# Pairing the rounds of two decoder stages: four streams of 256 tokens in step instead of two, and the last stage's result buffers waited for one by one

**Profile.** One profiled execution on the slowest core, in us unless ns is written; L12 is line 12 of the kernel. 1 busy time (PEld: TensorE's weight loads), 2 busy tenths in 40 slices (PEclk: granted clock), 3 DMA queues, 4 the chain that ended last, 5 costly groups with the idle time before them and its releaser, 6 DMA issues.

```text
span 1621.6 us, 27079 instructions
## 1 busy us (share of the span) xinstructions
PE 1108.1 (68%) x10287; PEld 894.2 (55%) x10287; DVE 964.6 (59%) x2664; ACT 531.6 (33%) x1141; POOL 434.1 (27%) x571
## 2 busy tenths in 40 slices
PE   4626436769676876686545448758889899897562
PEld 2615315446464664476434347747677677685452
DVE  6594976666656546523665511159697796886511
ACT  2535433445433433332210125402513315024021
POOL 2020200332213323302311620076152241441203
PEclk7556566889777777788765669979999999898576
DMA  9000100000000002064000238710000000001053
GB/s 301 15 13 1 33 1 2 7 1 8 1 2 7 1 25 81 4 214 160 23 7 1 98 97 269 231 27 18 18 1 2 8 2 8 1 27 79 20 136 79
DMA packets 66287, 82.22 MB, mean 51 GB/s; under 512 B 17704, under 2 KB 53232, under 8 KB 65904
## 3 DMA queue, kind: packets, MB, share of 16 engines
q1 hardware_dynamic: 62064, 72.09, 14.4%
q0 software_dynamic: 4096, 8.40, 1.8%
HBM read 65.13 MB, written 15.34 MB: 50 GB/s over the span
## 4 chain that ended last, share of the span: by engine, by line
PE 47%; DVE 27%; ACT 7%; POOL 7%; DMA 6%; issue 5%; SPq 0%; DVEq 0%; POOLq 0%; ACTq 0%
PE psum L496 39%; PE psum L500 8%; DMA region_a<-e_dram 4%; DVE stats L1401 3%; POOL rstd L2268 2%; DVE soft L1787 2%; ACT mT L1094 2%; DVE mx L1790 2%; DVE region_b L2000 1%; DVE mv L1405 1%; ACT L1084 1%; POOL sorted_dram L2379 1%; ACT t_b L1110 1%; POOL soft L2314 1%; POOL sorted_dram L2427 1%
## 5 line engine op out<-in xcount | busy, mean ns | idle before, releaser
L496 PE MATMUL psum<-xnT,wd 128*128 128x256 f32 x608 | 167.6, 428 | 6.0 <-DVE soft L1787 4.5
L1084 ACT ACTIVATE soft<-soft 128x512 f32<-128x512 f32 (+1 forms) x146 | 88.8, 608 | 199.0 <-POOL soft L2314 174.9
L2266 POOL TENSOR_TENSOR veps<-mv,eps 128x2 f32<-128x2 f32 (+1 forms) x92 | 19.3, 210 | 484.1 <-DVE mv L1405 483.3
L500 PE MATMUL psum<-consts,xn 128*128 128x128 f32 x128 | 38.8, 404 | 160.8 <-DVE xn L1411 160.2
L2314 POOL TENSOR_TENSOR soft<-soft,mx 128x512 f32<-128x512 f32 x96 | 100.0, 1043 | 176.6 <-DVE mx L1790 176.6
L496 PEld LDWEIGHTS psum<-xnT,wd 128*128 128x128 f32 x608 | 124.2, 214 | 29.8 <-DVE soft L1787 8.1
L1088 ACT ACTIVATE probsT<-psum 128x512 f32<-128x512 f32 (+1 forms) x170 | 90.1, 559 | 93.4 <-PE psum L500 84.2
L500 PE MATMUL psum<-consts,soft 128*128 128x128 f32 (+1 forms) x568 | 92.3, 289 | 40.8 <-DVE soft L1606 14.9
L500 PEld LDWEIGHTS psum<-consts,xn 128*128 128x128 f32 x128 | 21.9, 171 | 176.7 <-issue 166.9
L496 PE MATMUL psum<-mT,t_b 128*64 128x256 f32 (+1 forms) x960 | 96.9, 342 | 12.3 <-ACT t_b L1110 12.2
L496 PE MATMUL psum<-wd,xnT 128*64 128x64 f32 (+5 forms) x672 | 92.1, 356 | 18.3 <-DVE xnT L1855 18.2
(11 more groups left out here) (385 smaller groups left out, 2527.3 us busy)
## 6 DMA issues: line engine op xcount, KB each, us to landing
region_a<-e_dram SPq DMA_DIRECT2D x39, 514.0 KB, 4.8
region_a<-e_dram SPq DMA_DIRECT2D x19, 768.0 KB, 6.0
wd<-wd_dram SPq DMA_DIRECT2D x1, 4454.0 KB, 24.1
region_b<-e_dram SPq DMA_DIRECT2D x1, 4096.0 KB, 13.6
ctxT<-ctxT_dram SPq DMA_DIRECT2D x15, 256.0 KB, 2.7
y_sorted_dram<-region_b SPq DMA_DIRECT2D x58, 64.0 KB, 4.6
region_b<-sorted_dram SPq DMA_DIRECT2D x13, 256.0 KB, 3.6
sorted_dram<-hpad SPq DMA_DIRECT2D x1, 3072.0 KB, 13.3
```

What stands on the lines that cost most here:

```text
L496: return nc.tensor.matmul(o, l, r, start=start, stop=stop)
L500: return nc.tensor.transpose(o, i, ident[0:n, 0:n])
L1084: own.did(nc.scalar.activation(o, i, f, **k), sig_)
L2266: own.did(G.tensor_tensor(W.veps[:, :], W.mv[:, :, 1], eps_c[:, 0:W.T], ALU.add))
```

**Timings so far.**

- measured time, median of 3: 1626.83 us (1623.01 to 1631.64)
- profiled execution: its own time: 1623.38 us
- profiled execution: span: 1621.6 us
- mean granted TensorE clock: 0.788
- TensorE matmul busy: 1108.1 us (68%)
- VectorE busy: 964.6 us (59%)
- ScalarE busy: 531.6 us (33%)
- GpSimd busy: 434.1 us (27%)
- DMA: 82.22 MB, mean 51 GB/s

**Task.**

```python
# layer 1
x = x + _L1_attn_ref(_layernorm(x), ...)             # 16 heads of 8, decay * causal, no softmax
x = x + _L1_xattn_ref(_layernorm(x), ctx, ctx, ...)  # 16 query heads, 4 KV heads, softmax, time bias
x = x + _L1_ffn_ref(_layernorm(x), ...)
#   h = layernorm(x); h = conv3(h); 16-head causal softmax attention with rope; x = x + y @ proj_w
#   h = layernorm(x); expert_idx = argmax(h @ router_w)         (4 experts)
#   x = x + silu(gate) * value @ expert_proj[expert_idx], gate and value from h @ expert_wv[expert_idx]
# layer 2
x = x + _L2_attn_ref(_layernorm(x), W_qkv)           # one head of 128, causal softmax
x = x + _L2_xattn_ref(_layernorm(x), ctx, W, b)      # x @ W1.T + mean over the context @ W2.T + b
x = x + _L2_ffn_ref(_layernorm(x), ...)              # sigmoid gates, top 2 of 8, gelu experts
# layer 3
x = x + _L3_attn_ref(...); x = x + _L3_xattn_ref(...)
#   _L3_ffn_ref: sel = argmax(softmax(x @ gate_w.T + gate_b))   (64 experts)
#   ys = x @ expert_w[sel] + expert_b[sel]
x = x + _L3_ffn_ref(_layernorm(x), ...)
```

**Modification.** Stages d1 and d2 take two rounds at a time. Rounds g = 0 and 1 remain of the four: stream s works on round 2g + s // 2, so that streams 0 and 1 have the first 512 tokens of a pair and streams 2 and 3 the other 512, and all four are emitted in step (LAG is 0). Streams 2 and 3 have buffers of their own (`set1`), laid in regions that the experts' weight ring and others use at other times; two of them are blanked by GpSimd at the start of d1. The streams' programs are the same instructions on 256 tokens, padded to a fixed number of steps. Signals of single names are gathered into one semaphore for each stage and stream. The parts of routing and scattering are now tiles 0 to 7 and tiles 8 to 15; the loads of the first four weight tiles wait for the second part's table; the gather ahead of d2 covers tiles 0 to 7 instead of 0 to 3. Stage d3 keeps its rounds. In the last part each of the four result buffers has a semaphore of its own, ScalarE and VectorE wait for one just before they write it in the next pass, and TensorE's wait at the end of a pass is gone.

```diff
@@ -75,16 +75,20 @@
 
 STEP0 = {"l1x": 0, "l1f": 4, "l3a": 0, "l3x": 4}
 STAGE = {"l1a": "d1", "l1x": "d1", "l1f": "d1", "l3a": "d3", "l3x": "d3"}
-SIGNALS = {"d1": {"xn": 8, "var": 5, "rstd": 5, "max": 8, "shift": 8, "exp": 8, "rowgroup": 9},
-           "d2": {"xn": 6, "var": 3, "rstd": 3, "max": 0, "shift": 0, "exp": 0, "rowgroup": 0},
-           "d3": {"xn": 4, "var": 2, "rstd": 2, "max": 4, "shift": 4, "exp": 8, "rowgroup": 3}}
+STREAMS, PAIRS = 4, 2
+ROUNDS = {"d1": PAIRS, "d2": PAIRS, "d3": GROUPS}
+ROUND_STEPS = {"d1": 37, "d2": 12}
+SIGNALS = {"d1": {"xn": 8, "var": 5, "rstd": 5, "max": 8, "shift": 8, "exp": 8, "rowgroup": 9, "ready": 2},
+           "d2": {"xn": 6, "var": 3, "rstd": 3, "max": 0, "shift": 2, "exp": 2, "rowgroup": 0, "ready": 2},
+           "d3": {"xn": 4, "var": 2, "rstd": 2, "max": 4, "shift": 4, "exp": 8, "rowgroup": 3, "ready": 16}}
+LAG = 0
 GROUPED = {"l1a": 0, "l1x": 1, "l1f": 2, "l3x": 0}
 SC64 = 64.0 ** -0.5
 N_NORMS = 4
 SLOT_TILES1, SLOT_TILES2 = TILES + E1 - 1, 2 * TILES + E2 - 1
 EXP1, EXP2 = 2 * DFF1 + 4 * D, DFF2 + 4 * D + 4
 RING, AHEAD = 4, 2
-PART_TILES = [slice(0, TILES - TPG), slice(TILES - TPG, TILES)]
+PART_TILES = [slice(0, TILES // 2), slice(TILES // 2, TILES)]
 EXPERTS, PICKS = {"m1": E1, "m2": E2}, {"m1": 1, "m2": 2}
 
...
@@ -165,6 +169,23 @@
 def pause(steps):
     for _ in range(steps):
         yield
+
+
+def padded(program, steps):
+    for _ in program:
+        steps -= 1
+        yield
+    assert steps >= 0
+    yield from pause(steps)
+
+
+def round_of(g, s):
+
+    return PAIRS * g + s // HALVES
+
+
...
@@ -392,8 +413,33 @@
                   veps=sb("veps1", [P, TPG]), mlw=mlw1, small=small_of[1], peak=gm[:, 7:8])
         WORK = [W0, W1]
 
-        def half(i):
-
+        set0 = dict(xg=xg[:, :, :], xn=xn[:, :, :], xnT=xnT[:, :], ctxT=ctxT[:, :], qT=qT[:, :], kT=kT[:, :], soft=soft[:, :, :],
+                    probsT=probsT[:, :, :], mT=mT[:, :, :], t_a=t_a[:, :, :], t_b=t_b[:, :, :], stats=stats[:, :, :], mv=mv[:, :, :],
+                    rstd=rstd[:, :], veps=veps[:, :], y_g=y_g[:, :, :], oT=oT[:, :], vbd=vbd[:, :, :, :, :], hpad=hpad[:, :, :],
+                    mx=mx[:, :, :], rs=rs[:, :, :], g4=g4[:, :, :], small=[small_of[i] for i in range(HALVES)])
+
+
+        at.update({"a": 0, "b": 0, "c": 0})
+        set1 = dict(xg=in_tiles(room("b", TOK)), xn=in_tiles(room("b", TOK)), xnT=room("b", TOK), qT=room("b", TOK), kT=room("b", TOK),
+                    y_g=in_tiles(room("b", TOK)), oT=room("c", TOK))
+        set1["small"] = [room("c", 256).rearrange("p (a k) -> p a k", a=8) for _ in range(HALVES)]
+        set1.update(soft=in_rows(room("a", 4 * TOK)), probsT=in_rows(room("a", 4 * TOK)),
+                    vbd=room("a", BPG * 144).rearrange("p (b q e d) -> p b q e d", b=BPG, q=8, e=2),
+                    hpad=room("a", BPG * (SEQ + 2)).rearrange("p (s t) -> p s t", s=BPG))
+        at.update({"b": 3648, "c": 1792})
+        set1.update(ctxT=room("b", TOK), t_a=in_rows(room("b", 3 * TOK)), mT=in_rows(room("b", 4 * TOK)),
+                    stats=room("b", 6 * TPG).rearrange("p (j k) -> p j k", j=TPG), mv=room("b", 2 * TPG).rearrange("p (j k) -> p j k", j=TPG),
+                    rstd=room("b", TPG), veps=room("b", TPG), mx=room("b", 8 * TPG).rearrange("p (j k) -> p j k", j=TPG),
+                    rs=room("b", 32 * HALVES).rearrange("p (i k) -> p i k", i=HALVES), g4=in_tiles(room("c", 256)), t_b=in_rows(room("c", 3 * TOK)))
+        assert at["a"] <= 6144 and at["b"] <= 8192 and at["c"] <= 4096
+
+        def half(s):
+
+            M, i = (set0, set1)[s // HALVES], s % HALVES
...
@@ -423,12 +472,12 @@
 
 
         S_ = A_ = B_ = C_ = D_ = R_ = E_ = Banks(
-            sig("psum_filled", 0), [sig("psum%d_read_by_act" % i, 0) for i in range(HALVES + 1)],
-            [sig("psum%d_read_by_dve" % i, 0) for i in range(HALVES + 1)], psum)
+            sig("psum_filled", 0), [sig("psum%d_read_by_act" % i, 0) for i in range(STREAMS + 1)],
+            [sig("psum%d_read_by_dve" % i, 0) for i in range(STREAMS + 1)], psum)
 
         def stage(d, name, s):
 
-            base = GROUPS * sum(SIGNALS[e][name] for e in SIGNALS if e < d)
+            base = sum(ROUNDS[e] * SIGNALS[e][name] for e in SIGNALS if e < d)
             return Part(sig(("d_" + name, s), 0), base, SIGNALS[d][name])
 
...
@@ -518,7 +567,7 @@
                 def src(j):
                     pe.wait_ge(xn_sig.sem, xn_sig.at(g, W.T * n + j))
                     if key[0][0] in ("l1m", "l2m"):
-                        return xn_keep[:, g * TPG + key[0][1] * T2 + j, :]
+                        return xn_keep[:, first_tile(g, key[0][1]) + j, :]
                     return W.xn[:, j, :]
                 turn(B, g, key, src, T=W.T)
...
@@ -999,18 +1046,21 @@
                         up(k + 1)
                     down(k)
 
-            def rounds(program, name):
-                for g in range(GROUPS):
-                    streams = [program(g, s, HALF[s]) for s in range(HALVES)]
-                    take_turns(*streams, *([route(name, 0)] if name and g == GROUPS - 1 else []))
-                if name:
-                    take_turns(route(name, 1))
-
-            rounds(program_d1, "m1")
+            def rounds(program, d, s):
+                for g in range(ROUNDS[d]):
+                    yield from padded(program(g, s, HALF[s]), ROUND_STEPS[d])
+
+            def four_streams(program, d, name):
+                take_turns(*(behind(rounds(program, d, s), LAG * (s // HALVES)) for s in range(STREAMS)),
+                           behind(route(name, 0), LAG + ROUND_STEPS[d]))
+                take_turns(route(name, 1))
+
+            four_streams(program_d1, "d1", "m1")
             experts("m1", SLOT_TILES1, (("gate", "act"), ("val", "dve")))
-            rounds(program_d2, "m2")
+            four_streams(program_d2, "d2", "m2")
             experts("m2", SLOT_TILES2, (("up", "act"),))
-            rounds(program_d3, None)
+            for g in range(GROUPS):
+                take_turns(*(program_d3(g, s, HALF[s]) for s in range(HALVES)))
 
             def gate_turn(q):
                 def src(j):
@@ -1074,8 +1124,6 @@
                     if q + 1 < QPP:
                         sorted_turn(q + 1)
                     blocks(q)
-                for i in range(2):
-                    E_.wait_read(pe, g, ("y", QPP - 1, i))
 
 
...
@@ -1388,8 +1441,9 @@
                 for q in range(QPP):
                     if q + 1 < QPP:
                         turned(q + 1)
+                    if g > 0:
+                        wait_load(act, ("y_out", q), g - 1)
                     evac(E_, own, g, ("y", q, 0), y_blocks[:, q, 0:512], rows=slice(0, BLOCK))
-                wait_load(act, "y_out", g, QPP)
 
 
...
@@ -1803,7 +1859,7 @@
             def program_d1(own, g, s, W):
                 XN = stage("d1", "xn", s)
                 ph = "d1_%d" % s
-                tiles = bass.ds(g * TPG + s * T2, T2)
+                tiles = slice(first_tile(g, s), first_tile(g, s) + T2)
                 norm_stats(own, g, x_all[:, tiles, :], ph, W)
...
@@ -1891,22 +1947,22 @@
             def program_d2(own, g, s, W):
                 XN = stage("d2", "xn", s)
                 ph = "d2_%d" % s
-                tiles = bass.ds(g * TPG + s * T2, T2)
-                if s == 0:
-                    wait_gathered(dve, "m1", g)
+                tiles = slice(first_tile(g, s), first_tile(g, s) + T2)
+                if s % HALVES == 0:
...
@@ -2149,19 +2205,22 @@
                         up(k + 1)
                     down(k)
 
-            def rounds(program, name):
-                for g in range(GROUPS):
-                    streams = [program(own, g, s, HALF[s]) for s in range(HALVES)]
-                    take_turns(*streams, *([route(own, name, 0)] if name and g == GROUPS - 1 else []))
-                if name:
-                    take_turns(route(own, name, 1))
+            def rounds(program, d, s):
+                for g in range(ROUNDS[d]):
+                    yield from padded(program(own, g, s, HALF[s]), ROUND_STEPS[d])
+
+            def four_streams(program, d, name):
+                take_turns(*(behind(rounds(program, d, s), LAG * (s // HALVES)) for s in range(STREAMS)),
+                           behind(route(own, name, 0), LAG + ROUND_STEPS[d]))
+                take_turns(route(own, name, 1))
 
             own = Own(dve, sig("dve_done", 0))
-            rounds(program_d1, "m1")
+            four_streams(program_d1, "d1", "m1")
             experts(own, "m1", SLOT_TILES1)
-            rounds(program_d2, "m2")
...
@@ -2246,9 +2305,10 @@
             for g in range(PASSES):
                 own = Own(dve, sig("dve_done", 0))
                 for q in range(QPP):
+                    if g > 0:
+                        wait_load(dve, ("y_out", q), g - 1)
                     b = E_.take(dve, g, ("y", q, 1))
```

(151 more changed lines are left out.)

35 lines of the change are left out of this document (18 added, 17 removed).

**Forecast.** In d1 and d2 no engine is full; the limit was taken as the latency of the chain from engine to engine. Terms -50 - 28 + 20 + 3 - 7 = -62 us made 1565 us, 8 in 10 between 1520 and 1605.

**Effect.** Change in run time: -2.5%.

The changed kernel takes 1588.17 us, median of 4 (1583.29 to 1591.86), against 1628.96 us (1623.01 to 1631.64) for the kernel before in 4 runs: a ratio of 0.9753, 95% interval 0.9712 to 0.9794. The forecast was 1565 us with a range of 1520 to 1605. The sign and the range hold; the gain is 40.8 us where 62 were forecast.

The account below looks back on a forecast made before the run.

Parts of the forecast that it names:

- The sign: Whole kernel: the change was predicted to make it faster, at 0.92, against same 0.03 and slower 0.05.
- 50 from d1: d1: about half of the 25 us a round that TensorE isn't busy goes, 12.5 us a round, 50 for four.
- 28 from d2: d2: 7 of VectorE's 12 idle us a round go, the small instructions' own gaps stay; 28 us for four rounds.
- 7 from the last part: Last part: two of three pass ends no longer wait for the store of 3.33 us, 7 us less.
- 23 given back in the tails: Behind d1 and d2, ahead of d2: 16 scatters and gathers at 1.25 us, 20 us, plus 3 for later weight loads.
- The rival forecast: d1 and d2: PSUM banks and each step's slowest engine make pairing bring nothing; 1643 us; slower had 0.05.

**Why the forecast had the direction right and the gain too large.**

The forecast was 62 us: 50 from d1, 28 from d2, 7 from the last part, and 23 given back in the tails. The trace has 32.9, 28.0, 9.0 (10.8 in the passes, less 1.8 behind them) and 29.9.

**The main cause of the gain is the pairing.** With d1 alone put back to two streams at a time, all else of the change kept, its second routing started 32.65 us later and the kernel took 1614.2 us against 1588.2. Up to 6.8 us of this aren't pairing's: that kernel's granted clock fell to 0.50 in two stretches of 6.8 us each in which TensorE was at work, and these cost it some 3 us each. Against the kernel before with the new routing split alone, pairing brings d1's second routing forward by 25.9 us (669.65 to 643.76 us). So pairing is worth 26 to 33 us in d1. In d2 the way to the second routing shortened from 169.5 to 141.5 us by the trace; no run undid d2 by itself. The tails alone, put on the kernel before, cost 17.6 us, and the last part's singly awaited buffers took its three passes from 49.4 to 38.6 us in the kernel before too.

**The step that failed: that half of TensorE's idle time in d1 would go.** The forecast took the 25 us in a round in which TensorE isn't busy for latency that two more streams would fill: 50 us for four rounds. It was mostly not latency: d1 gained 32.9 us, and some 7 of these go with the shorter first routing (the new split alone, on the kernel before, brought 7.0), which the forecast didn't count, so pairing fell short by more than the total shows. Three kinds of step make up a round, and each stream has to pay most of its share in each:

- Where TensorE is full, nothing is to be had: between 282 and 302 us of the changed kernel it is busy without a gap.
- Where VectorE does the norms, its instructions stand one behind the other. From the residual's addition ahead of the convolution to the convolution this took 6.9 us for two streams and takes 12.2 us for four, 3.4 and 3.1 us a stream.
- In the step with the convolution and the rope the chain is serial inside the step: VectorE's program for a stream waits for TensorE's product before the next stream's convolution is emitted. That is 5.75 us a stream however many there are. VectorE's wait in it was 17.3 us over d1 before and is 17.4 after; one more step boundary there took 20 us off d1 by the traces, with four streams (the kernel went from 1588.2 to 1562.6 us) and with two alike.

The waits of the two traces over d1 show it (us in total, times, longest). TensorE's in the kernel before, for the norms (L1411, the round's last one under the name region_a) and for the convolution (L1855):

```profile
PE psum L500 <- DVE xn L1411: 47.6, 22, 5.0
PE psum L496 <- DVE xnT L1855: 18.2, 8, 3.7
PE psum L500 <- DVE region_a L1411: 12.1, 8, 2.2
```

and in the changed kernel, where the second set's convolution goes by the name of its region:

```profile
PE psum L549 <- DVE xn L1465: 33.0, 6, 9.3
PE psum L545 <- DVE region_b L1911: 14.7, 4, 3.7
...
PE psum L545 <- DVE xnT L1911: 9.0, 4, 3.7
PE psum L549 <- DVE region_a L1465: 6.9, 8, 3.0
```

The wait for the norms fell from 59.7 to 39.9 us, a third and not half. The wait for the convolution rose from 18.2 to 23.7 us: it is 3.67 us for each stream of a round but the first, whose wait is 0.8 to 0.9, and with four streams in a round more of them are not the first. In all, TensorE's idle time in d1 is 111.4 us with pairing undone and 92.0 with it, its busy time 307.6 and 294.8 us.

**A second reading failed too, made after the result:** that the streams should be staggered, since in step they are all in a TensorE stretch or all in a VectorE stretch. Streams 2 and 3 emitted 9 steps behind made the kernel 1601.2 us and 18 steps behind 1623.4 us, against 1588.2 in step. The Trainium skill, Perfetto Trace Analysis, section Optimization Strategy, says that where the most contended engine changes over time, performance may be improved by interleaving those regimes. These two runs don't show it: interleaved by whole steps on in-order queues, VectorE's wait for scores in d1 rose from 11.9 to 39.8 us.

**d2 came out as forecast, 28.0 us,** by a sum of the same kind as d1's, but this is in part a matter of the border. The 28.0 us are counted from the start of the last gather ahead of d2. Counted from VectorE's first instruction of d2, which in the changed kernel comes 2.4 us ahead of that gather and in the kernel before 2.7 us behind its start, d2 went from 166.8 to 143.9 us, 22.9 less, and the gathers cost 5.1 us less. Idle time of VectorE did go, as forecast: it was 64.5 us of 169 and is 40.4 of 142. But TensorE's wait for the gates of a stream is 28.1 us over d2 after 30.3 before, 3.9 us at the longest in both, so there too one step costs each stream the same whatever the number of streams.

**The tails were mis-sized by 7 us, 29.9 against 23.** The scatters and gathers cost what was forecast, 5.0 and 10.2 us behind d1 and d2 and 5.0 us ahead of d2; the step that the sum left out is the counting that gives the tokens of 8 tiles their places. Behind d2 TensorE's counting took 10.65 us where it had taken 5.53, behind d1 6.97 where it had taken 3.56, all at clock 0.50. Some of it comes back where the first routing got shorter: on the kernel before, the same split brought the second routing of d1 7.0 us forward, and split and tails together cost 17.6 us by the medians, 21.0 by the profiled executions. In the changed kernel that gain lies inside d1's 32.9 us.

**The last part was near: 7 us forecast, 10.8 measured for the passes.** Two stores were counted at 3.33 us, 6.6 us by the trace. The rest, which the forecast took for nothing, is mostly the clock: behind the two awaited stores the granted clock was 0.50 and 0.54, and TensorE's next 16 matmuls took 3.67 and 3.46 us where the same ones now take 1.96 us. With the passes run into one another it stays at 1.00.

**The rival forecast,** that eight PSUM banks and in-order queues would make pairing bring nothing, is out for streams in step: it asked for 1643 us.

**What to carry to other kernels.**

Before counting on more streams to fill an engine's idle time, follow one step of the chain through all streams: if its length for each stream is the same with one stream more, it is work or a chain inside the step, and streams don't help. Look in each engine's program for a wait on another engine between two pieces of work of the same step. A step boundary at that place costs a line, and here gave 20 us beside the 26 to 33 us that a whole second set of buffers gave in the same stage. Count what the larger unit puts behind the last barrier as well, in scatters and in the arithmetic that grows with the tiles.

**What was not expected of the hardware.**

The granted clock shows the regimes better than the busy shares do. In d1 it is 1.00 in most of the TensorE stretches (0.98 over 392 to 432 us) and 0.50 in the convolution step, in which TensorE is busy 11.18 of 23.0 us. These are its two levels, 2.4 and 1.2 GHz (the Trainium skill, TensorE: Matmul & The Clock Gate, Part 1, names the same two; the trace agrees). Pairing made both stretches twice as long and moved the mean of d1 only from 0.81 to 0.83. The mean doesn't say what the clock gave, though: with pairing undone it was 0.83 as well, and TensorE was busy 307.6 us with the matmuls that take 294.8 us in the changed kernel. How much of these 12.9 us is the clock's, and how much of it lay on the chain, wasn't separated. A fall of 6.8 us under a full TensorE, from 1.00 to 0.50, made one round 2.7 us longer, 40 matmuls instead of 50 in the same 5 us.
